# Routed experts as one list of 95 token blocks in five chains, in place of 32 expert slots of fixed size

## The diff under test

The (token, expert) pairs are sorted into one list of 95 blocks of 128, each block of one expert, with as many blocks for an expert as its tokens need; blocks beyond the need are empty. The list is cut into five chains of 19 blocks, which are worked on in turn (`listed(k)`). Each chain has one fixed place for W1 and one for W2. Before each block a gather of 2 MB in bf16 is issued for each; where the block has the expert of the block ahead of it in its chain, or in an empty block at the end, all its indices are out of bounds and nothing is fetched. The places of chains 3 and 4 lie in the accumulator's SBUF, so the accumulator is stored to DRAM after the shared expert and loaded again before the last projection. Tokens are gathered block by block from a DRAM copy of the latent instead of being scattered, so the zeroed `xs` goes. Both products now have 128 tokens stationary, and the hidden layer is transposed on TensorE. Outside the experts, the product for the keys' and values' latent runs by chunk of the input as it lands, two column groups at a time, and the accumulator's load starts after the input's; `yl` is zeroed during heads 2, 4 and 6.

```diff
+NYT = 5
+NCH = 5
+CHAIN = 19
+NB = NCH * CHAIN
+
+
+def listed(k):
+    return (k % NCH) * CHAIN + k // NCH
...
+    W1_AT = [AB + 0, AB + 32768, AB + 65536, 0, 32768]
+    W2_AT = [AB + 16384, AB + 49152, AB + 81920, 16384, 49152]
+    w1s = [sb(f"w1s{j}", [128, 8192], BF16, W1_AT[j]) for j in range(NCH)]
+    w2s = [sb(f"w2s{j}", [128, 8192], BF16, W2_AT[j]) for j in range(NCH)]
...
+        for m0 in range(0, LC, 2):
+            for m in (m0, m0 + 1):
+                for wi in range(3):
+                    take(rot(m, wi), ("kv", m, wi))
+            for fc in range(DC):
+                if m0 == 0 and fc % 4 == 0:
+                    t.wait_ge(s_wkv[fc // 4], 16)
+                    t.wait_ge(s_x0[fc // 4], 16)
+                for m in (m0, m0 + 1):
+                    for wi, (w0, w1) in enumerate(KWIN):
+                        b = rot(m, wi)
+                        ins = t.matmul(
+                            pwin(b)[:, 0:w1 - w0],
+                            wkvb[:, (fc * LC + m) * 128:(fc * LC + m) * 128 + 128],
+                            x0b[:, fc * TH + w0:fc * TH + w1],
+                            start=(fc == 0), stop=(fc == DC - 1))
+                        if fc == DC - 1:
+                            ins.then_inc(full[b], 1)
...
+        def x_transposes(k):
+            take("pT1", ("xT", k))
+            t.wait_ge(s_xst[k % 3], 16 * (k // 3 + 1))
+            for lc in range(MC):
+                ins = t.transpose(pT1[:, lc * 128:(lc + 1) * 128],
+                                  xst[k % 3][:, lc * 128:(lc + 1) * 128], ident[:, :])
+            ins.then_inc(full["pT1"], 1)
+
+        def h_transposes(k):
+            take("pT2", ("hT", k))
+            t.wait_ge(s_hb, 2 * k + 2)
+            for ic in range(MC):
+                ins = t.transpose(pT2[:, ic * 128:(ic + 1) * 128],
+                                  hb[:, ic * 128:(ic + 1) * 128], ident[:, :])
+            ins.then_inc(full["pT2"], 1)
+
+        def first_product(k):
+            j = k % NCH
+            t.wait_ge(s_w1[j], 16 * (k // NCH + 1))
+            evicted(("xT", k))
+            for wi in range(2):
+                b = ["pA.0", "pA.1"][wi]
+                take(b, ("w1", k, wi))
                 for lc in range(MC):
+                    ins = t.matmul(pwin(b), xT[k % 2][:, lc * 128:(lc + 1) * 128],
+                                   w1s[j][:, lc * 1024 + wi * 512:lc * 1024 + wi * 512 + 512],
+                                   start=(lc == 0), stop=(lc == MC - 1))
                 ins.then_inc(full[b], 1)
+
+        def second_product(k):
+            j = k % NCH
+            t.wait_ge(s_w2[j], 16 * (k // NCH + 1))
+            evicted(("hT", k))
+            pb = pair(k)
+            take(pb, ("w2", k))
+            for ic in range(MC):
+                for wi in range(2):
+                    ins = t.matmul(pwin(f"{pb}.{wi}"),
+                                   hT[k % 2][:, ic * 128:(ic + 1) * 128],
+                                   w2s[j][:, ic * 1024 + wi * 512:ic * 1024 + wi * 512 + 512],
+                                   start=(ic == 0), stop=(ic == MC - 1))
+            ins.then_inc(full[pb], 1)
+
+        x_transposes(0)
+        for k in range(NB):
+            first_product(k)
+            if k + 1 < NB:
+                x_transposes(k + 1)
+            if k > 0:
+                second_product(k - 1)
+            h_transposes(k)
+        second_product(NB - 1)
...
+        step(v.tensor_copy(same[:, 0:1], inside[:, 0:1]))
+        step(v.tensor_tensor(same[:, 1:NB], own[:, 1:NB], own[:, 0:NB - 1], ALU.is_equal))
+        step(v.tensor_tensor(same, same, inside[:, 0:NB], ALU.mult))
+        step(v.scalar_tensor_tensor(own, same, float(NOTOKEN), own, ALU.mult, ALU.add))
+        step(v.tensor_copy(widx[:, :], own))
...
+            g.dma_start(wkvb[:, q * 2048:(q + 1) * 2048], d_wkv[:, q * 2048:(q + 1) * 2048]
+                        ).then_inc(s_wkv[q], 16)
             g.dma_start(
                 x0b[:, q * 4 * TH:(q + 1) * 4 * TH].rearrange("p (m t) -> p m t", m=4),
                 d_xkv[q * 512:(q + 1) * 512, :].rearrange("(m p) t -> p m t", p=128)
             ).then_inc(s_x0[q], 16)
-        g.dma_start(wkvb[:, :], d_wkv).then_inc(s_wkv, 16)
...
-            u0, u1 = NU * h // NH, NU * (h + 1) // NH
-            b0, nb = BLOCK0[u0], BLOCK0[u1] - BLOCK0[u0]
-            g.dma_start(d_xs[b0 * 128:(b0 + nb) * 128].rearrange("(b p) l -> p b l", p=128),
-                        zero[:, :].unsqueeze(1).to_broadcast([128, nb, 1024])
-                        ).then_inc(s_zero, 16)
+            if h in (2, 4, 6):
+                g.dma_start(d_yl[h // 2 - 1].rearrange("(p b) (h l) -> p (b h) l", p=128, h=2),
+                            zero_f[:, :].unsqueeze(1).to_broadcast([128, 16, 512])
...
+        def load_w1(k):
+            n = listed(k)
             g.indirect_dma_start(
+                out=w1s[k % NCH][:, :], out_offset=None, in_=d_w1,
+                in_offset=bass.IndirectOffsetOnAxis(ap=widx[:, n:n + 1], axis=0),
+                bounds_check=last_w, oob_is_err=False).then_inc(s_w1[k % NCH], 16)
+
...
+        def load_x(k):
+            n = listed(k)
+            g.indirect_dma_start(
+                out=xst[k % 3][:, :], out_offset=None, in_=d_xl,
+                in_offset=bass.IndirectOffsetOnAxis(ap=meta_i[:, 2 * n:2 * n + 1], axis=0),
+                bounds_check=last_tok, oob_is_err=False).then_inc(s_xst[k % 3], 16)
...
         def send(c):
-            tt = c // 8
-            g.indirect_dma_start(
-                out=d_xs, out_offset=bass.IndirectOffsetOnAxis(ap=slots[:, c:c + 1], axis=0),
-                in_=xlt[:, tt * 1024:(tt + 1) * 1024], in_offset=None,
-                bounds_check=last_slot, oob_is_err=False).then_inc(s_xs, 16)
             g.indirect_dma_start(
...
+                if S4 == 3 and mi == 0:
+                    g.wait_ge(s_xl, 16 * NQT)
+                    load_w1(0)
+                if S4 == 3 and mi == 1:
+                    load_w2(0)
+                if S4 == 3 and mi == 2:
+                    load_w1(1)
+                if S4 == 3 and 3 <= mi < 6:
+                    if mi == 3:
+                        g.wait_ge(s_meta, 16)
+                        g.wait_ge(s_const, 9)
+                    load_x(mi - 3)
...
+                if S4 == 3 and mo == 1:
+                    produced(g, ("up", SC - 1, 1))
+                    load_w2(1)
+                if S4 == 3 and mo == 3:
+                    load_w1(2)
+        produced(g, ("dn", 3, DC - 1))
+        load_w2(2)
+        for k in (3, 4):
+            g.wait_ge(s_spill[2 * k - 6], 64)
+            load_w1(k)
+            g.wait_ge(s_spill[2 * k - 5], 64)
+            load_w2(k)
...
+        for k in range(NB):
+            produced(g, ("w1", k, 1))
+            if k + NCH < NB:
+                load_w1(k + NCH)
+            if k + 3 < NB:
+                load_x(k + 3)
+            if k > 0:
+                produced(g, ("w2", k - 1))
+                if k - 1 + NCH < NB:
+                    load_w2(k - 1 + NCH)
+                add_y(k - 1)
+            if k == NB - NCH + 1:
+                g.dma_start(fc2a[:, :].rearrange("p (m c) -> p m c", m=8),
+                            d_fc2[0:8].rearrange("m p c -> p m c")).then_inc(s_fc2, 16)
...
+        for q in range(4):
+            y.wait_ge(s_x0[q], 16)
+        for q in range(4):
+            produced(y, ("q", 2 * q, 1))
+            y.dma_start(acc[:, q * 4096:(q + 1) * 4096].rearrange("p (m t) -> p m t", m=4),
+                        d_xkv[q * 512:(q + 1) * 512, 128:1152].rearrange("(m p) t -> p m t", p=128)
+                        ).then_inc(s_acc, 16)
         for tt in range(NQT):
+            read_out(y, ("fc1", tt, 0))
+            read_out(y, ("fc1", tt, 1))
+            y.dma_start(d_xl[tt * 128:(tt + 1) * 128], xlt[:, tt * 1024:(tt + 1) * 1024]
+                        ).then_inc(s_xl, 16)
+        y.wait_ge(s_xs, 16 * 64)
+        y.dma_start(meta_i[:, :], d_meta.rearrange("(p x) c -> p (x c)", p=128)
+                    ).then_inc(s_meta, 16)
+        for m in range(DC):
+            read_out(y, ("dn", 3, m))
+            y.dma_start(d_acc[:, m * 1024:(m + 1) * 1024], acc[:, m * 1024:(m + 1) * 1024]
+                        ).then_inc(s_spill[m // 4], 16)
+        def load_yt(tt):
             if tt >= NYT:
                 y.wait_ge(s_ysum, 2 * (tt - NYT) + 2)
             for j in range(NYL):
                 y.dma_start(yt[tt % NYT][j][:, :], d_yl[j][tt * 128:(tt + 1) * 128]
                             ).then_inc(s_yt[tt % NYT], 16)
+        for i in range(NYB):
+            y.wait_ge(s_ys[i], 16 * len(range(i, NB, NYB)))
+        for tt in range(NYT):
+            load_yt(tt)
+        for q in range(4):
+            y.dma_start(acc[:, q * 4096:(q + 1) * 4096], d_acc[:, q * 4096:(q + 1) * 4096]
+                        ).then_inc(s_back[q], 16)
+        for tt in range(NYT, NQT):
+            load_yt(tt)
```

(164 more changed lines are left out.)

144 lines of the change are left out of this document (49 added, 95 removed).

## What the kernel has to compute

```python
x_lat = x @ fc1_w.T                                   # [T, 1024]
h = relu2(jnp.einsum('tl,eil->eti', x_lat, w1))       # 32 experts, each 1024 x 1024
h = h * cw.T[:, :, None]                              # 8 nonzero weights per token
y_lat = jnp.einsum('eti,eli->tl', h, w2)
routed = y_lat @ fc2_w.T
shared = relu2(x @ shared_up_w.T) @ shared_down_w.T
```

## Baseline

| what | value |
|---|---|
| time, median of 3 runs | 2958.85 us (2952.82 to 3051.46) |
| time of the profiled execution | 2939.27 us |
| its span on core 0, the slowest | 2937.7 us |
| spans of the 8 cores | 2898.1 to 2937.7 us |
| TensorE busy | 2432.2 us (83%) |
| VectorE, ScalarE, GpSimd busy | 921.0, 735.3, 841.1 us |
| HBM read, written | 472.63 MB, 165.38 MB |
| expert stage, first matmul of L552 to last of L569 | 1484.5 to 2732.3 us |
| second to fourth quarter of the shared expert | 990 to 1484.5 us |

### Profiler output for the unedited kernel

The page is one execution under the profiler, slowest core; times in us unless marked ns, Lnnn a source line. Parts: engine busy times, 40 slices in busy tenths (PEclk is TensorE's granted clock), DMA queues, the critical chain, the costliest instruction groups (busy, mean ns, idle before and its releaser), DMA issues.

```text
span 2937.7 us, 37430 instructions; the slowest of 8 cores (2898.1 to 2937.7 us)
## 1 busy us (share of the span) xinstructions
PE 2432.2 (83%) x13008; PEld 1203.4 (41%) x13008; DVE 921.0 (31%) x1484; ACT 735.3 (25%) x1380; POOL 841.1 (29%) x759
## 2 busy tenths in 40 slices
PE   0889889795699876878798999999999989999391
PEld 0444444342554332333344444444455545444130
DVE  0133333214423102020233333333334433333337
ACT  0344444202112010202022232232233323332011
POOL 1011011001200245441213434434344444443103
PEclk9887777798589998999999999999999999999695
DMA  9544445660004686768649888888899999999802
GB/s 213 145 135 119 139 130 170 147 114 14 15 1 65 84 101 99 111 102 119 115 91 157 160 155 162 162 162 157 165 169 163 170 182 177 182 182 169 229 0 115
DMA packets 161123, 385.17 MB, mean 131 GB/s; under 512 B 48000, under 2 KB 53264, under 8 KB 160304
## 3 DMA queue, kind: packets, MB, share of 16 engines
q0 software_dynamic: 109120, 309.77, 60.5%
q1 hardware_dynamic: 51824, 73.00, 8.1%
HBM read 472.63 MB, written 165.38 MB: 217 GB/s over the span
## 4 chain that ended last, share of the span: by engine, by line
PE 64%; DMA 14%; DVE 6%; issue 6%; ACT 5%; another core or an unknown queue 3%; POOL 1%; SPq 1%; DVEq 0%; ACTq 0%; POOLq 0%
PE pA L552 15%; PE pB L569 9%; PE pC L569 9%; PE pA L507 6%; PE pA L339 5%; DMA ups<-up 4%; DMA dns<-dn 4%; DMA w2s<-w,widx 3%; PE pB L520 3%; PE pA L414 3%; PE pA L480 2%; ACT xT L738 2%; PE pB L466 2%; PE pT L533 2%
## 5 line engine op out<-in xcount | busy, mean ns | idle before, releaser
L552 PE MATMUL pA<-xT,w1s 128*128 128x512 bf16 (+23 forms) x3008 | 533.1, 336 | 9.9 <-ACT ub L749 7.6
L749 ACT ACTIVATE ub<-pA 128x512 f32<-128x512 f32 x376 | 224.1, 597 | 861.9 <-PE pA L552 840.8
L1176 POOL DMA_INDIRECT yl<-ysb,meta_i x162 | 266.8, 1647 | 568.2 <-DVE ysb L1012 404.3
L552 PEld LDWEIGHTS pA<-xT,w1s 128*128 128x128 bf16 x3008 | 278.3, 98 | 260.9 <-issue 17.4
L1003 DVE TENSOR_TENSOR hT<-ub 128x512 bf16<-128x512 f32 x376 | 259.1, 692 | 283.6 <-ACT ub L749 282.5
L569 PE MATMUL pB<-w2s,hT 128*128 128x512 bf16 x1296 | 297.0, 383 | 21.7 <-DMA w2s<-w,widx 20.6
L569 PE MATMUL pC<-w2s,hT 128*128 128x512 bf16 x1296 | 294.6, 381 | 6.6 <-DMA w2s<-w,widx 6.6
L507 PE MATMUL pA<-x1b,ups 128*128 128x512 bf16 x1024 | 242.6, 400 | 47.9 <-DMA ups<-up 47.9
L569 PEld LDWEIGHTS pB<-w2s,hT 128*128 128x128 bf16 x1296 | 126.3, 99 | 173.2 <-issue 28.2
L569 PEld LDWEIGHTS pC<-w2s,hT 128*128 128x128 bf16 x1296 | 126.1, 98 | 156.6 <-issue 9.4
L1012 DVE TENSOR_SCALAR ysb<-pB,meta_i 128x1024 f32<-128x1024 f32 x81 | 104.0, 1284 | 270.4 <-PE pB L569 270.4
(11 more groups left out here) (183 smaller groups left out, 2515.2 us busy)
## 6 DMA issues: line engine op xcount, KB each, us to landing
xst<-xs SPq DMA_DIRECT2D x30, 1024.0 KB, 18.5
xs<-zero POOLq DMA_DIRECT2D x7, 2816.0 KB, 13.8
ups<-up POOLq DMA_DIRECT2D x32, 512.0 KB, 8.8
dns<-dn POOLq DMA_DIRECT2D x64, 256.0 KB, 4.8
yl<-zero POOLq DMA_DIRECT2D x3, 4096.0 KB, 43.2
yt<-yl SPq DMA_DIRECT2D x24, 512.0 KB, 16.6
xs<-zero POOLq DMA_DIRECT2D x5, 2304.0 KB, 12.4
xst<-xs SPq DMA_DIRECT2D x11, 768.0 KB, 8.6
```

The source lines that it names most:

```text
L552: ins = t.matmul(pwin(b)[:, 0:nc_u], w1s[sl][:, lc * 1024 + mi * 128:lc * 1024 + (mi + 1) * 128], xT[u % 2][:, lc * 512:lc * 512 + nc_u], ...
L749: s.activation(ub[mi % 2][:, :], pwin(b), AF.Relu).then_inc(done[b], 1)
L1176: g.indirect_dma_start(out=d_yl[k % NYL], out_offset=bass.IndirectOffsetOnAxis(ap=meta_i[:, 2 * k:2 * k + 1], axis=0), in_=ysb[k % NYB][:, ...
```

## Measured

Change in run time: -5.5%.

The kernel after takes 2809.06 us (median of 4 runs, 2794.77 to 2899.34); the kernel before, 2975.12 us (median of 4, the three from ahead of the prediction and one more; 2952.82 to 3051.46). The ratio is 0.9449, with a 95% interval of 0.9331 to 0.9568: about 5.5% faster. Some executions, as the longest of each four, run in a slower state of the chip; the ratios and intervals in this document leave these out, while medians and extremes are of all. The slowest core of the profiled execution is now core 2, and the cores no longer agree: their spans go from 2745.8 to 2812.8 us, where they lay between 2898.1 and 2937.7 us.

The account below looks back on a forecast made before the run. Transfers were taken to bind the expert stage, with TensorE close behind before the change. Sum: 2959 - 108 (experts) - 48 (start) - 45 (shared expert) - 5 (output projection) + 27 (end) = 2780 us, range 2650 to 2890 us.

Parts of the forecast that it names:

- the terms of the sum: Forecast changes to 2959 us: experts 108 gained, start 48, shared expert's weight waits 45, output projection 5, end 27 lost.
- The expert stage, forecast at 1140 us: Routed experts: 1087 us of transfers (weights, additions into yl, token gathers, accumulator store) plus 5%, from 1247.80 us; 108 us gained.
- sized at 780 us: TensorE's work in the expert stage: 697 us for 95 blocks of 32 matmuls, estimated 780 us with 190 groups of transposes.
- the 5% for bunches of loads: Expert stage: with one place for a chain, loads come in bunches, so 5% is added to 1087 us, giving 1140 us.
- The quarters of the shared expert, forecast at 45 us gained: Waits for up and down weights, 48.7 and 47.9 us, shrink, while the fourth quarter gets larger gathers; 45 us gained.
- lose the token scatters of two quarters: Shared expert: its waits for up and down weights lose the token scatters of two quarters, within the 45 us gain.
- The start, forecast at 48 us gained: Kernel start: the 77.9 us wait for first weights becomes a start after the first quarter; input must still land; 48 us gained.
- 40 us had been worked out: Kernel start: the input's 6.9 MB at the software queue's 174 GB/s take 40 us to land.
- The end, forecast at 27 us lost: Kernel end: loading the accumulator back costs 27 us by the hardware queue's rate.
- The 5 us for the output projection: Zeroing moved away from the output projection gives 5 us.
- The way to the other side: Expert stage grows to 1320 us as TensorE waits at bunched gathers; kernel 2960 us, no faster; no separate chance given.

## Afterwards

### Why the prediction was right, and where its terms were not

The forecast was 2780 us, a gain of 179; the kernel took 2809.06 us against 2975.12, a gain of 166. The direction and the size were right, and the two largest terms were off: the expert stage in its size, the shared expert in its cause. That 166 comes so near to 179 is in part luck. Between the two traces of core 2, the slowest core after, the gain is 121 us; the terms of the sum came to 31, -5, 55, 58 and -18 us there, where 48, 5, 45, 108 and -27 had been forecast. On core 0, the slowest before, from whose trace the terms had been taken, the span fell by 188 us, from 2937.7 to 2749.8. That the cores would part was in no term.

**The main cause of the gain** on core 2 is the place of small writes in DRAM. In the second and third quarter of the shared expert, whose products the change left as they were, eight-byte records (token and weight of a slot) and rows of tokens had been scattered through the queue that also brings the shared expert's weights. The change drops the token rows and writes the records 760 bytes apart instead of side by side. That stretch got 77 us shorter, of 121 us in all: from 393.50 to 316.37. With the records alone put back side by side it took 369.01 us, 52.6 more; with the token scatters alone put back, 330.17, 13.8 more; with both, 392.89, and the profiled execution of the kernel 2900.61 us against 2814.32. The routed experts, the object of the change, gave 58 us on that core: they stopped being close to TensorE's limit (1169.58 of 1254.34 us busy before, 817.37 of 1196.20 after) and are bound by the transfers of weights, which the change does not lessen (32 pairs before, 35 after; a pair is W1 and W2 of one expert).

**The expert stage, forecast at 1140 us with 1087 us of transfers.** The work was sized well: on core 2, 35 pairs of weights were moved, as forecast, at 23.6 us each (forecast 24), and the stage's DMA work (the mean busy share of the DMA engines times the length) is 0.91 of 1196.2 us, 1089 us. That transfers bind is shown: with three quarters of the expert matmuls left out the stage still took 1144.2 us, and with 30 of 35 pairs of weights left out but every gather still issued, 793.7 us. TensorE, sized at 780 us, was busy for 817.37 at a mean granted clock of 0.85; it did not set the time. The mis-sized term is the 5% for bunches of loads: the stage was 10% above its DMA work. With the tokens loaded in plain rows by the hardware queue, instead of gathered behind weights in the software queue, the stage took 1141.9 us at a DMA share of 0.99, so about half of the excess went with that; how much of it is the order in the queue and how much the gather is open. The other cores took 1119.8 to 1176.2 us. The number of pairs does not order them: core 0 with 34 pairs took 1119.8 us, core 1 with 32 took 1153.2, core 7 with 36 took 1174.7. What sets a core's excess was not tested. A pair is 8.39 MB of fp32 in 23.6 us, about 356 GB/s. The Trainium skill, "HBM Reference", section "Specifications (TRN2)", gives about 358 GB/s as a core's share of the memory; the figures agree, but no run here tells a limit of the memory from one of the DMA engines.

**The quarters of the shared expert, forecast at 45 us gained.** The net of -77.1 and +22.1 us is a gain of 55 us, close to it, but the step "lose the token scatters of two quarters" named the wrong transfer. The scatters' 16.8 MB cost 13.8 us by themselves. The eight-byte records, which had no price in the forecast, cost 52.6 us where they were written side by side, and moving them apart was most of the gain; so the nearness of 45 to 55 is luck. A queue was judged by its bytes, and these were 64 KB. The fourth quarter took 22.1 us more; the waits for up and down weights there, behind its first product, went from 32.1 to 55.8 us, beside the larger first gathers of the experts' weights and the first ones of tokens, which stand in the same queue. No run left these gathers out, so that they are the cause is argued and not shown.

**The start, forecast at 48 us gained.** It gave 31.1 us. The mechanism is the one named: TensorE begins at 21.55 us instead of near 78, and waits 35.1 us for the chunks of the input. The input took until 52.6 us to land, by the chain of waits, where 40 us had been worked out from the software queue's rate in the whole span. These 12.6 us are most of the 17 us missing.

**The end, forecast at 27 us lost.** It lost 18.5 us: the wait for the sums of the experts' results grew from 40.1 to 59.5 us while 8.4 MB of accumulator came back. The 5 us for the output projection did not show: the stretch from the first key projection to the first down product took 4.7 us more.

**The way to the other side**, an expert stage of 1320 us by bunches, did not come: the stage stood 107 us above its DMA work, and the DMA share was still 0.91.

### What to carry to other kernels

Where an engine and the transfers are both above 0.9 of a stage, taking work from the engine buys little until the transfers shrink too; price the bytes first, and test it by leaving out most of the matmuls. Do not judge small scattered writes by their bytes alone: ask where they land, and which weights stand behind them in the same queue. The tile that TensorE waits for may only be the last in a full line: move it to another queue before you blame it. Forecast the slowest core of the kernel after, which need not be the slowest before.

### What the runs showed of the hardware

- 64 scatters of 128 records of eight bytes made their stretch 52.6 us longer (369.01 against 316.37 us) when the records of one expert lay side by side in DRAM than when they lay 760 bytes apart, with the same 64 scatters issued. Why is open. The table of 95 KB read back eight bytes at a time took 53.9 us to land, and 17.9 us when read in long rows.
- A gather whose indices are out of bounds still makes a packet for each index: with 60 more gathers fetching nothing, the queue's packets stayed at 82240 and those under 512 B rose by 7680, which is 60 x 128. They did not bind: with 30 of 35 pairs of weights left out and all 190 weight and 95 token gathers issued, the stage took 793.7 us, of which TensorE was busy for 738.72.
- The software queue as a whole, whose bytes are counted as they land, in bf16 for weights, moved 174 to 175 GB/s of its busy time, with weight rows of 4 KB before and of 16 KB after.
